# A two-layer graph network on one core: projections stored without bias and taken from PSUM by two engines, bias added on GpSimd in a later stage

### What does this kernel compute?

```python
def gat(x, src, dst, ea):                      # self loops are appended to the edges
    xp = (x @ lin_W.T).reshape(n, 4, 64)
    att = s_src[src] + s_dst[dst] + edge part  # s_* are xp times attention vectors
    exps = exp(leaky(att) - seg_max[dst])
    alpha = exps / (segment_sum(exps, dst)[dst] + 1e-12)
    return segment_sum(xp[src] * alpha, dst).reshape(n, 256) + bias
x = layernorm(x + gat(x, src, dst, edge_attr_32))
x = layernorm(x + mlp_layer(x, edge_attr_128, src, dst))
```

### Which lines change?

The evacuation no longer adds the bias. DVE copies tiles 0 and 2 of a group with `tensor_copy`; ACT copies tiles 1 and 3 after its second and fourth source one-hot, ahead of its next copy of turned x or of turned one-hots. In the node stage POOL adds the bias to the loaded rows of x, ahead of the power, and DVE's sum with x waits for that. Four start-up semaphores become one that counts up; what is waited for there is the same.

```diff
             def project(pe, g, t, acc):
                 k, j = divmod(t, U)
                 pe.wait_ge(xt_a, U * g + k + 1)
-                need(pe, pr_d, G * g + t - 1)
+                need(pe, (pr_d, pr_a)[t % 2], U * g + t // 2)
...
-                nc.vector.tensor_tensor(xps[s][:, t, :], acc[:, 0:XW], biasx[:], ALU.add).then_inc(pr_d, 1)
+                nc.vector.tensor_copy(xps[s][:, t, :], acc[:, 0:XW]).then_inc(pr_d, 1)
+
+            def evacuate_odd(act, g, s, i, t, acc):
+                if t == 1:
+                    need(act, xp_stored[s], 32 * i)
+                act.wait_ge(pr_psum, G * g + t + 1)
+                nc.scalar.copy(xps[s][:, t, :], acc[:, 0:XW]).then_inc(pr_a, 1)
...
                             for k in range(U):
                                 for j in range(U):
                                     sides(c, g, s, U * k + j)
+                                evacuate_odd(act, g, s, i, 2 * k + 1, XO[1])
                                 if not late(g, 1):
                                     if k == 0:
                                         copy_x(act, g + 1, 0)
...
                         def store_x(act, g, s, i):
-                            act.wait_ge(pr_d, G * (g + 1))
+                            act.wait_ge(pr_d, U * (g + 1))
+                            act.wait_ge(pr_a, U * (g + 1))
...
-                                evacuate_x(dve, g, s, i, j, XO[j % 2])
+                                if j % 2 == 0:
+                                    evacuate_x(dve, g, s, i, j, XO[0])
                                 find(g, s, j)
...
+                    def add_bias(g, s, i, last):
+                        pool.wait_ge(n_x[s], 16 * (i + 1) + 16 * last)
+                        nc.gpsimd.tensor_tensor(xin[s][:], xin[s][:], biasx[:, 0:D].unsqueeze(1).to_broadcast([P, G, D]), ALU.add)\
+                            .then_inc(n_b, 1)
...
+                    add_bias(0, 0, 0, False)
 
                     def body(g, s, i, last):
+                        if not late(g, 1):
+                            add_bias(g + 1, 1 - s, i if s == 0 else i + 1, late(g, 2))
                         power(g, s)
                         if not late(g, 2):
                             gather(g + 2, s)
...
-                        dve.wait_ge(n_x[s], 16 * (i + 1) + 16 * last)
+                        dve.wait_ge(n_b, g + 1)
```

More of the change, by code:

```diff
@@ L228, in gnn_kernel @@
             ioi = alloc(ph, "ioi", [P, max(NT, P)], i32)
-            s_zero, s_const = sem("w_zero"), sem("w_const")
+            zeroed, s_const = sem("zeroed"), sem("w_const")
             s_attl, s_mm, s_ev = sem("w_att"), sem("w_mm"), sem("w_ev")
@@ L261, in _ @@
                 def _(sp):
-                    sp.wait_ge(s_zero, 1)
+                    sp.wait_ge(zeroed, 1)
                     with nc.allow_non_contiguous_dma(reason="small weight vectors"):
@@ L287, in _ @@
                         act.dma_start(w1s[0:n, k, :], W1[a:a + n, :]).then_inc(s_attl, 16)
-                    act.wait_ge(s_zero, 1)
+                    act.wait_ge(zeroed, 1)
                     for r in STACK:
@@ L301, in _ @@
                     nc.vector.memset(b0s[:], 0.0)
-                    nc.vector.memset(ab[:], 0.0).then_inc(s_zero, 1)
+                    nc.vector.memset(ab[:], 0.0).then_inc(zeroed, 1)
                     c = Count(dve, s_ev)
@@ L385, in gnn_kernel @@
             x_loaded, xp_stored = sems("p_x_loaded"), sems("p_xp_stored")
-            xt_psum, xt_a, pr_psum, pr_d, sd_ok = (sem("p_xt_psum"), sem("p_xt_act"), sem("p_pr_psum"),
-                                                   sem("p_pr_dve"), sem("p_s_dst"))
+            xt_psum, xt_a, pr_psum, pr_d, pr_a, sd_ok = (sem("p_xt_psum"), sem("p_xt_act"), sem("p_pr_psum"),
+                                                         sem("p_pr_dve"), sem("p_pr_act"), sem("p_s_dst"))
             XB = B[6]
@@ L1317, in gnn_kernel @@
             n_il, n_exl, n_exp, n_row = sem("n_il"), sem("n_exl"), sem("n_exp"), sem("n_row")
-            n_var, n_pow = sem("n_var"), sem("n_pow")
+            n_var, n_pow, n_b = sem("n_var"), sem("n_pow"), sem("n_bias_added")
             n_che, n_chr, n_stat, n_nm, n_x1, n_rc = sem("n_chain_exp"), sem("n_chain_row"), sem("n_stat"), sem("n_nm"), sem("n_x1"), sem("n_rc")
@@ L1564, in gnn_kernel @@
             ed_ld, gath, o_st = sems("u_e_loaded"), sems("u_gathered"), sem("u_out_added")
-            v_init, v_sum, v_chain, k_ld = sem("u_init"), sem("u_sum"), sem("u_chain"), sems("u_keys_loaded")
+            v_sum, v_chain, k_ld = sem("u_sum"), sem("u_chain"), sems("u_keys_loaded")
             p_t, p_e, p_l, p_q, p_c = (sem("u_transposed"), sem("u_e_transposed"),
@@ L1636, in _ @@
                 def _(pe):
-                    pe.wait_ge(v_init, 1)
+                    pe.wait_ge(zeroed, 2)
                     def transposes(g, s, k):
@@ L1740, in _ @@
                 def _(act):
-                    act.wait_ge(v_init, 1)
+                    act.wait_ge(zeroed, 2)
                     def hidden0(g, s, k):
@@ L1816, in _ @@
                     c.did(nc.vector.memset(h2[0][:, 2, :].bitcast(f32), 1.0))
-                    nc.vector.memset(h2[1][:, 2, :].bitcast(f32), 0.0).then_inc(v_init, 1)
+                    nc.vector.memset(h2[1][:, 2, :].bitcast(f32), 0.0).then_inc(zeroed, 1)
                     c.wait()
@@ L1921, in body @@
                             add_rest(g + 2, s)
-                    dve.wait_ge(v_init, 1)
+                    dve.wait_ge(zeroed, 2)
                     add_first(0, 0, 0)
@@ L1945, in gnn_kernel @@
             y_ld, o_st = sems("f_loaded", SLOTS), sems("f_stored", SLOTS)
-            f_init, f_chain, f_var, f_pow, f_nm, f_xo = (sem("f_init"), sem("f_chain"), sem("f_var"),
+            f_chain, f_var, f_pow, f_nm, f_xo = (sem("f_chain"), sem("f_var"),
                                                                  sem("f_pow"), sem("f_nm"), sem("f_xo"))
@@ L1960, in _ @@
                     if FULL < SLOTS:
-                        sp.wait_ge(f_init, 1)
+                        sp.wait_ge(zeroed, 3)
                     for b in range(BLOCKS):
@@ L1970, in _ @@
                     if FULL < SLOTS:
-                        nc.vector.memset(y[FULL][:], 0.0).then_inc(f_init, 1)
+                        nc.vector.memset(y[FULL][:], 0.0).then_inc(zeroed, 1)
                     c = Count(dve, f_chain)
```

### Where does the old version spend its time?

How to read it: one execution, slowest core, us unless ns; L and a number is a source line. 1 busy time by engine, 2 the same in 40 slices (tenths; PEclk the granted TensorE clock), 3 DMA queues, 4 the chain that set the end, 5 groups by cost and what they waited for, 6 DMA issues and landing times. The chain is left out here.

```text
span 4820.1 us, 84218 instructions
## 1 busy us (share of the span) xinstructions
PE 3965.1 (82%) x23542; PEld 3290.1 (68%) x23542; DVE 3725.2 (77%) x11627; ACT 3086.4 (64%) x7157; POOL 2973.6 (62%) x2765
## 2 busy tenths in 40 slices
PE   5799999977777399999999799999999999999300
PEld 3466666655555299999999687787787777777200
DVE  6899999978888599898989476666666666666564
ACT  6866666645555166666666476777677777667575
POOL 1055556567777355555555387777777777777332
PEclk9999999989999699999999899999999999999655
DMA  3255555558666599999999666667666667666696
GB/s 105 50 171 167 170 170 168 167 146 215 199 203 198 170 360 364 351 367 354 366 359 351 192 152 152 148 154 153 150 154 152 149 153 154 149 152 154 210 397 268
DMA packets 717981, 1007.82 MB, mean 209 GB/s; under 512 B 186918, under 2 KB 591354, under 8 KB 704238
## 3 DMA queue, kind: packets, MB, share of 16 engines
q0 software_dynamic: 160768, 323.45, 29.9%
q10 hardware_dynamic: 245565, 375.01, 21.6%
q1 hardware_dynamic: 311309, 305.32, 20.0%
HBM read 572.02 MB, written 431.82 MB: 208 GB/s over the span
## 5 line engine op out<-in xcount | busy, mean ns | idle before, releaser
L1465 PE MATMUL bank<-w0r,n_x1T 128*128 128x406 f32 x4704 | 903.0, 351 | 41.6 <-ACT n_pa L1513 39.3
L1465 PEld LDWEIGHTS bank<-w0r,n_x1T 128*128 128x128 f32 x4704 | 868.2, 190 | 64.8 <-ACT n_pa L1513 62.9
L1609 POOL DMA_INDIRECT out_x<-u_sums,u_row x392 | 634.8, 1619 | 143.5 <-issue 117.1
L1661 PE MATMUL bank<-u_h,w1r 128*108 128x512 f32 (+1 forms) x2646 | 687.7, 405 | 0.0
L635 POOL DMA_INDIRECT DS<-payload,rank_int x392 | 377.2, 962 | 478.9 <-DVE rank_int L810 388.3
L1341 POOL DMA_INDIRECT n_cg<-CT,n_last x392 | 446.9, 1140 | 174.4 <-issue 95.2
L1661 PEld LDWEIGHTS bank<-u_h,w1r 128*108 128x108 f32 (+1 forms) x2646 | 442.1, 174 | 127.3
L890 POOL DMA_INDIRECT xg<-XP,ds x392 | 411.4, 1049 | 128.7 <-issue 123.3
L1592 POOL DMA_INDIRECT u_pa<-PA,key_int x392 | 387.5, 988 | 167.3 <-issue 122.3
L1661 PE MATMUL bank<-w2r,u_h 108*128 108x256 f32 x3528 | 479.4, 280 | 0.0
L427 PE MATMUL bank<-wst,xT 128*128 128x264 f32 x1568 | 421.5, 392 | 50.6 <-DVE xps L436 50.3
(11 more groups left out here) (316 smaller groups left out, 10071.2 us busy)
## 6 DMA issues: line engine op xcount, KB each, us to landing
PA<-n_pa ACTq DMA_DIRECT2D x98, 816.0 KB, 6.4
PB<-n_pb ACTq DMA_DIRECT2D x98, 812.0 KB, 9.2
XP<-xps ACTq DMA_DIRECT2D x98, 528.0 KB
CT<-ct ACTq DMA_DIRECT2D x98, 528.0 KB
n_xp<-XP SPq DMA_DIRECT2D x98, 528.0 KB
xin<-in_x SPq DMA_DIRECT2D x97, 512.0 KB
n_x<-in_x SPq DMA_DIRECT2D x97, 512.0 KB, 9.9
out_x<-n_x ACTq DMA_DIRECT2D x97, 512.0 KB, 5.0
```

Of the source, the lines that this page charges most:

```text
L1465: o = nc.tensor.matmul(acc, xT[s][p][:, k, e], w0r[q][:, 2 * half + k, :], start=(n == 0), stop=(n == len(terms) - 1))
L1609: pool.indirect_dma_start(out=out, out_offset=bass.IndirectOffsetOnAxis(ap=si[s][:, j:j + 1], axis=0), in_=yo[s][:, j, :], in_offset=None, ...
L1661: o = nc.tensor.matmul(acc, a[p], b[q], start=(start and n == 0), stop=(stop and n == 2))
```

### How long did it take before?

| what | value |
|---|---|
| profiled execution | 4821.78 us, span 4820.1 us |
| rank stage, 300 to 1000 us: busy PE, DVE, ACT, POOL | 655.48, 688.70, 470.98, 416.08 of 700 us |
| node stage, 1700 to 2600 us: busy PE, DVE, ACT, POOL | 860.11, 810.80, 563.27, 495.34 of 900 us |
| DMA share in the two stretches | 0.52, 1.05 |
| first and last start of the evacuation L436 | 220.4 and 1011.9 us, 98 groups of 4 |
| first and last start of the node sum L1390 | 1647.1 and 2673.1 us, 98 times |
| ACT copy of a 128 x 260 bank (L1097, message stage) | 0.38 us |
| POOL select over 128 x 128 (L486) | 308 ns |

### What was expected?

DVE (98% busy) looked like the rank stage's bound, with PE at 94%; in the node stage PE was 96% busy and DMA full. 4817 - 15 (rank) + 10 (node) gave about 4812 us, range 4776 to 4850.

### What happened to the run time?

Change in run time: +3.6%.

The changed kernel takes 4988.19 us (median of 8 runs, 4977.79 to 5007.72) against 4816.69 us for the kernel before (8 runs): a ratio of 1.0361 with a 95% interval of 1.0338 to 1.0383, 171.5 us slower. The forecast was 4812 us with a range up to 4850.

The account below looks back on a forecast made before the run.

Parts of the forecast that it names:

- POOL's add takes 1.3 to 2.5 us and fits into 3.0 us of idle time before the power: Node stage: POOL's add over 128 x 1024, estimated at 1.3 to 2.5 us, fits its 3.0 us idle if x is there.
- The loss in the node stage comes from x landing late: Node stage: x lands 10 us after issue, so a late power delays gathers; loss 0.1 us a group, 10 us.
- its likeliest case: Whole kernel: 4817 - 15 + 10, about 4812 us; faster by over 0.2% was given a chance of 0.38.
- the sentence on the other side: Node stage: late x or DVE and POOL blocking each other slips power and gathers 0.4 us, ranks gain nothing: 4856 us; slower 0.28.
- The path from a late x over the power and the gathers to VectorE: Node stage: late x delays power, then gathers, for which DVE already waits 0.56 us a group; loss 0.1 us a group.
- two of four evacuations leave DVE, 81 us, but only about 15 us arrive: Rank stage: DVE sheds 0.83 us a group, 81 us; PE 94% busy leaves at most 49 us; expected 0.15 a group.
- 0.6 was forecast: Rank stage: tile 3 waits for ACT to empty bank 1, starting near 605.9 instead of 605.27, which puts back 0.6 us.
- the 0.28 us a group of waiting for DVE's one-hots: Rank stage: PE's wait for DVE's one-hots, 0.28 us a group, was to go too, within the expected 0.15 us gain.

### Why was the forecast wrong?

**The main cause.** The changed kernel is 171.5 us slower because VectorE's small copy within SBUF stands still until GpSimd's add of the bias has ended. In the node stage the copy of four reciprocal counts per partition took 2.19 us on average instead of 0.16, and in the timeline it ended 0.03 us after the add. The time of a group of the node stage rose from 10.58 to 12.34 us, 97 x 1.76 = 171 us. With that copy alone turned into a reduce with the same result the kernel took 4841.4 us, beside 4825.6 us for the kernel before. With the add left out it took 4815.2 us, and with the same add on a scratch tile that nobody waits for it took 4993.5 us.

The sum per group closes: the copy +2.03 us, the variance sum +0.05 (0.22 instead of 0.17), the two products of rows and weights +0.09 (1.25 and 1.28 instead of 1.23 and 1.22). Against that DVE's wait for gathered rows shrank from 47.7/86 = 0.55 to 13.5/72 = 0.19 us, -0.37. Together +1.80 from a stretch of 900 us of each trace, against 1.76 over the stage.

The Trainium skill, "SBUF — State Buffer", section "Who interferes with whom", states that DVE and GpSimd share one pair of SBUF ports as an exclusive lock for a whole instruction, and that copies and scalar operations in a two-port mode take it while `tensor_reduce` on trn2 never does. The trace agrees on both: the copy was held for 2.03 us on average, and the reduce in its place took 0.15 us. It does not agree that every GpSimd instruction holds VectorE for its whole length: GpSimd's power over four elements took 1.05 us, and operations with two inputs in SBUF that started under it were at most 0.03 us longer than usual. There the measurement decides; its lines are in the last part.

**Step by step.**

- *POOL's add takes 1.3 to 2.5 us and fits into 3.0 us of idle time before the power.* The size was just above the upper end: 2.56 us on average. That it fits was right in the changed kernel: POOL still idled 2.3 us before the power. The Trainium skill, "GPSIMD Engine Reference", section "3.1 Elementwise — side-by-side cycle accounting", gives 4497 ns for a `tensor_tensor` add of 2048 elements; half of that is an estimate of 2.25 us, a little under the 2.56 measured.
- *The loss in the node stage comes from x landing late, so that power and gathers slip, and is 0.1 us a group.* This is the step that failed. POOL waited for x 2.1 us over 73 groups in all, and the power waited for DVE, not for the add. The forecast looked for the cost only on the engine that got the work, and priced contention at nothing in its likeliest case. The term that was missing was the standstill of DVE, which was already busy for 90% of that stage: 2.03 us a group in the one small copy, 1.76 us a group in the stage. GpSimd's idle time before the power was time in which it waited for DVE's variance sum, so an add put there ran beside DVE's work towards it. In the sentence on the other side the forecast did name DVE and POOL holding each other up, but gave the whole slip 0.4 us a group and so 4856 us, 132 us too low.
- *The path from a late x over the power and the gathers to VectorE.* It did not show in any run. With the small copy turned into a reduce GpSimd waited 0.43 us a group for x, so x did land late there, and the node stage took 10.82 instead of 10.58 us a group. But DVE's wait for gathered rows, through which the forecast had the loss arrive, fell from 0.61 to 0.31 us a group (1850 to 2550 us in both traces). What grew was again VectorE's held instructions, the variance sum by 0.42 us and a product by 0.10. How much of that comes from the add being late with x was not separated.
- *In the rank stage two of four evacuations leave DVE, 81 us, but only about 15 us arrive.* That most of it would not arrive was right. DVE's busy share fell from 98% to 89%, yet with GpSimd's add left out the kernel took 4815.2 us beside 4825.6 us for the kernel before, 10 us less (3 to 16), and in the changed kernel the stage's own time fell by 6 us. The wait of TensorE on VectorE's evacuation became one on ScalarE's, and VectorE now waits for TensorE, as the profile after shows in these groups of 300 to 1000 us (idle before and its releaser in the last columns):

```profile
L427 PE MATMUL bank<-wst,xT 128*128 128x264 f32 x1390 | 373.1, 391 | 44.0 <-ACT xps L442 24.7 <-issue 19.4
...
L786 DVE CUSTOM_DVE_ANT_0 found<-bank,onehot,earlier 128x392 f32<-128x392 f32 x347 | 213.2, 614 | 64.4 <-PE bank L722 64.1
```

The projections' idle time stayed at 44.0 us, from 44.5 before: about as much went in as came out. The timeline after shows the projection of tile 3 behind ScalarE's copy of tile 1, which comes after two one-hots, as forecast:

```profile
600.63 0.35 ACT L442 COPY xps<-bank 128x264 f32<-128x264 f32 x1
...
601.13 1.13 PE L427 MATMUL bank<-wst,xT 128*128 128x264 f32 x4 [0.56 <-ACT xps L442]
```

From the start of the turned one-hots to this projection there are now 609.17 - 603.32 = 5.85 us, before 605.27 - 600.07 = 5.20 us: 0.65 us later, where 0.6 was forecast. The term of this part that was wrong is another one, the 0.28 us a group of waiting for DVE's one-hots that was to go too. In the kernel before (300 to 1000 us) it stands with the weight loads, while the multiplications of the same line have no idle time:

```profile
L731 PE MATMUL bank<-identh,onehot 128*128 128x128 f16 x348 | 34.6, 222 | 0.0
L731 PEld LDWEIGHTS bank<-identh,onehot 128*128 128x128 f16 x348 | 19.9, 97 | 24.4 <-DVE onehot L394 23.7
```

So it was not TensorE time to be won, and the stage gained 0.06 us a group instead of 0.15.

- *Dropping the bias makes the evacuation itself cheaper?* The forecast did not count on it, rightly: DVE's copy from the bank took 0.418 us and its add 0.415 us.

### What carries over to other kernels?

Before moving elementwise work to GpSimd, list the VectorE instructions that can start while it runs: a copy or scalar operation within SBUF, however small, or an operation with two inputs there can cost the whole rest of the GpSimd instruction (here 2.03 us for four elements per partition), and everything behind it on VectorE is late with it. Idle time of GpSimd that ends with a result of VectorE, as before the power here, is no free place for it: VectorE is at work on that result. Where the work must stay on GpSimd, cut it into several instructions, or give the small VectorE operation another form (here a reduce), and judge by the mean duration of small VectorE instructions, since the profile books the standstill as busy time. Work taken off an engine that is 98% busy brings little when another chain, here TensorE and ScalarE in turn, is only some hundredths shorter.

### What did the runs show of the hardware that was not expected?

The standstill does not scale with the VectorE operation: a copy of four elements per partition took up to 2.39 us. It goes by kind: of the instructions that started under the add, copies and scalar sums within SBUF ended with it, while statistics (0.41 us), aggregates (0.16 us) and the reduce (0.15 us) took their usual time. An addition or product with two inputs in SBUF can be held too. In this stretch of the changed kernel x had landed late, and the add ran under the products:

```profile
2321.61 1.23 DVE L1403 TENSOR_TENSOR n_row<-n_cg,n_exp 128x1024 f32<-128x1024 f32 x1
2321.88 3.19 POOL L1361 TENSOR_TENSOR n_x<-n_x,biasx 128x1024 f32<-128x1024 f32 x1 [1.37 <-DMA n_x<-in_x]
2322.75 3.40 DVE L1403 TENSOR_TENSOR n_xp<-n_xp,n_exp 128x1024 f32<-128x1024 f32 x1
```

The add took 3.19 instead of 2.4 us: the first product still ran for 0.96 us after it began (until 2322.84), and the add is 0.8 us longer than usual. The second product took 3.40 instead of 1.22 us and ended 1.08 us after the add. Each engine waited for the other in turn. GpSimd's add took 0.78 us for 256 columns and 2.4 to 2.6 us for 1024, so four pieces (3.1 us) cost about 0.6 us more of GpSimd than the one of 2.56 us.

Not every GpSimd instruction holds VectorE up. In the node stage of the kernel before, the maximum of two small tiles in SBUF started 79 times under GpSimd's power over four elements, 0.25 us or more after its start, and took 0.18 us at most, as everywhere else. A small operation that started within 0.07 us of the power's start, 50 times, took 0.20 us at most instead of 0.17. One of the maxima:

```profile
2105.68 1.05 POOL L1348 TENSOR_TENSOR n_rstd<-n_var,n_half 128x4 f32<-128x4 f32 x1 [2.57 <-DVE n_var L1405]
...
2106.04 0.18 DVE L1371 TENSOR_TENSOR n_max<-n_self,n_cg 128x16 f32<-128x16 f32 x1
```

The products of 1024 columns that started under the indirect gathers which GpSimd issues (0.95 us and more each) took their usual 1.22 us too. So the length that the profile shows for a GpSimd instruction is not by itself the time for which VectorE can be held. Which part of the power takes its 1.05 us is not shown.
